# Attention: PSUM copied out at a slot's end, sums inverted later, projections on evenly spaced steps

## The edit

At step 1 of a slot VectorE copies the sums (`den`) and the values (`yv`) of the slot before out of PSUM in four copies. Units and the slot after next wait for the copies (`v_cp`) instead of the product (`v_y`). ScalarE takes Ln of `den` at step 3 and Exp at step 4, in place, 128 partitions at once; VectorE multiplies at step 5. The table of units is made by a function that puts the 20 projections of a pair at even distances over the steps from step 3 of each slot on; units of the last pair come up to two steps later.

```diff
-UNITS_AT = {
-    (0, 4): [("K", 0)],
-    (1, 4): [("K", 1)], (1, 6): [("K", 2)], (1, 8): [("K", 3)], (1, 10): [("K", 4)], (1, 12): [("K", 5)],
-    (2, 4): [("K", 6)], (2, 5): [("R", 0)], (2, 6): [("K", 7)], (2, 7): [("R", 1)], (2, 8): [("Q", 0)], (2, 9): [("R", 2)],
-    (2, 10): [("Q", 1)], (2, 11): [("R", 3)], (2, 12): [("Q", 2)], (2, 13): [("R", 4)], (2, 14): [("Q", 3)], (2, 15): [("R", 5)],
-    (2, 16): [("V", 0)], (2, 17): [("R", 6)], (2, 18): [("R", 7)], (2, 19): [("V", 1)], (2, 21): [("V", 2)],
-    (3, 4): [("R", 8)], (3, 5): [("V", 3)], (3, 6): [("R", 9)], (3, 8): [("R", 10)], (3, 9): [("V", 4)], (3, 10): [("R", 11)],
-    (3, 13): [("V", 5)], (3, 14): [("B", 0)], (3, 17): [("V", 6)], (3, 21): [("V", 7)],
-}
-LN_STEPS = {1: (7, 9, 11, 13), 2: (8, 12, 16, 20), 3: (8, 12, 16, 20)}
-WO_STEPS = {1: (4, 5, 6, 7, 8, 9, 10, 11), 2: (4, 6, 8, 10, 12, 14, 16, 18), 3: (4, 6, 8, 10, 12, 14, 16, 18)}
+def unit_steps():
+    at = {}
+    free = [(s, k) for s in range(4) for k in range(K0, S0[s + 1] - S0[s])]
+    main = [("K", i) for i in range(8)] + [("Q", i) for i in range(4)] + [("V", i) for i in range(8)]
+    row = 0
+    for i, key in enumerate(main):
+        p = (2 * i + 1) * len(free) // (2 * len(main))
+        at.setdefault(free[p], []).append(key)
+        if i < 12:
+            at.setdefault(free[p + ROW_LATER], []).append(("R", row))
+            row += 1
+    at.setdefault(free[len(free) * 3 // 4], []).append(("B", 0))
+    return at
+K0 = 3
+ROW_LATER = 4
+UNITS_AT = unit_steps()
+LN_STEPS = {1: (8, 10, 12, 13), 2: (9, 13, 17, 21), 3: (9, 13, 17, 21)}
+WO_STEPS = {1: (6, 7, 8, 9, 10, 11, 12, 13), 2: (6, 8, 10, 12, 14, 16, 18, 20), 3: (6, 8, 10, 12, 14, 16, 18, 20)}
...
 # TensorE, unit()
             if slot >= 1:
-                e.wait_ge(v_y, 2 * slot)
+                e.wait_ge(v_cp, slot)
 # TensorE, values(), k == 0
                 if slot >= 2:
-                    e.wait_ge(v_y, 2 * (slot - 1))
+                    e.wait_ge(v_cp, slot - 1)
 # ScalarE
-        def denominator(slot):
-            e.wait_ge(p_pv, slot // 4 * NST + S0[slot % 4 + 1])
-            if slot >= 1:
-                e.wait_ge(a_rl, slot)
-            e.activation(lnS[0:64, :], pa[slot % 2][64:128, 0:512], AF.Ln).then_inc(a_lnl, 1)
-            e.activation(lnS[64:128, :], pa[slot % 2][0:64, 512:1024], AF.Ln).then_inc(a_lnl, 1)
-            e.wait_ge(a_lnl, 2 * slot + 2)
-            if slot >= 1:
-                e.wait_ge(v_y, 2 * slot)
-            e.activation(rden[:, :], lnS[:, :], AF.Exp, scale=-1.0).then_inc(a_rl, 1)
+        def denominator_log(slot):
+            e.wait_ge(v_cp, slot + 1)
+            e.activation(den[:, :], den[:, :], AF.Ln).then_inc(a_lnl, 1)
+        def denominator_inverse(slot):
+            e.wait_ge(a_lnl, slot + 1)
+            e.activation(den[:, :], den[:, :], AF.Exp, scale=-1.0).then_inc(a_rl, 1)
...
-            if k == 1 and n > 1:
-                denominator(4 * j + s - 1)
+            if k == 3 and n > 3:
+                denominator_log(4 * j + s - 1)
+            if k == 4 and n > 4:
+                denominator_inverse(4 * j + s - 1)
 # VectorE
+        def copied(slot):
+            e.wait_ge(p_pv, slot // 4 * NST + S0[slot % 4 + 1])
+            if slot >= 1:
+                e.wait_ge(v_y, slot)
+            acc = pa[slot % 2]
+            e.tensor_copy(den[0:64, :], acc[64:128, 0:512])
+            e.tensor_copy(den[64:128, :], acc[0:64, 512:1024])
+            e.tensor_copy(yv[0:64, :], acc[0:64, 0:512])
+            e.tensor_copy(yv[64:128, :], acc[64:128, 512:1024]).then_inc(v_cp, 1)
         def weighted(slot):
             e.wait_ge(a_rl, slot + 1)
-            for hh in range(2):
-                e.tensor_tensor(y_sb[hh * 64:(hh + 1) * 64, j * TOK + s * 512:j * TOK + (s + 1) * 512],
-                                pa[slot % 2][hh * 64:(hh + 1) * 64, hh * 512:(hh + 1) * 512],
-                                rden[hh * 64:(hh + 1) * 64, :], ALU.mult).then_inc(v_y, 1)
+            e.tensor_tensor(y_sb[:, j * TOK + s * 512:j * TOK + (s + 1) * 512], yv[:, :], den[:, :], ALU.mult).then_inc(v_y, 1)
...
+            if k == 1 and n > 1:
+                copied(slot - 1)
             for x, (c, q0, w, c0) in enumerate(parts):
                 if k >= 8 * s:
                     ...          # mask of step n
             for key in units_at(j, s, k):
                 unit(slot, key)
-            if k == 2 and n > 2:
+            if k == 5 and n > 5:
                 weighted(slot - 1)
```

More of the change, by code:

```diff
@@ L238, in build_nc @@
     oL = (cur[0] + 63) // 64 * 64
-    lnS = place("lnS", [128, 512], F32)
-    rden = place("rden", [128, 512], F32)
+    den = place("den", [128, 512], F32)
+    yv = place("yv", [128, 512], F32)
     endA = cur[0]
@@ L356, in build_nc @@
     v_y = sem("v_y")
+    v_cp = sem("v_cp")
     v_z1 = sem("v_z1")
@@ L454, in unit @@
                 if i % 8 == 0:
-                    e.wait_ge(v_y, 2 * (4 * 7 + tt // 4 + 1))
+                    e.wait_ge(v_y, 4 * 7 + tt // 4 + 1)
                 for ic in range(8):
@@ L641, in scalar_program @@
                 moments(4 * (s - 1) + LN_STEPS[s].index(k))
-        denominator(4 * NPAIR - 1)
+        denominator_log(4 * NPAIR - 1)
+        denominator_inverse(4 * NPAIR - 1)
         for tt in range(12, 16):
@@ L804, in vector_program @@
                 normed(4 * (s - 1) + LN_STEPS[s].index(k))
+        copied(4 * NPAIR - 1)
         weighted(4 * NPAIR - 1)
```

## The computation

```python
# attention, B=4, S=4096, D=1024, 16 heads of 64
attn = einsum('bhqd,bhkd->bhqk', Q, K) * scale        # causal
y = einsum('bhqk,bhkd->bhqd', softmax(attn), V) @ W_O.T
x = layernorm(x + y)
# then a mixture of 8 experts, top 2, hidden 2816
x = layernorm(x + alpha * moe(rmsnorm(x)))
```

## Baseline

| | before |
|---|---|
| median of 3 executions | 2446.24 us (2444.61 to 2541.13) |
| the profiled execution, its own time | 2445.43 us |
| its span on the slowest core | 2443.8 us |
| spans of the 8 cores | 2425.5 to 2443.8 us |
| mean granted TensorE clock of the cores | 0.927 to 0.93 |
| busy: TensorE, ScalarE, VectorE | 87%, 37%, 30% |

### One profiled run, no edit

How to read it: one execution, slowest core, us unless ns; L and a number is a source line. 1 busy time by engine, 2 the same in 40 slices (tenths; PEclk the granted TensorE clock), 3 DMA queues, 4 the chain that set the end, 5 groups by cost and what they waited for, 6 DMA issues and landing times.

```text
span 2443.8 us, 43739 instructions; the slowest of 8 cores (2425.5 to 2443.8 us)
## 1 busy us (share of the span) xinstructions
PE 2129.7 (87%) x15292; PEld 1288.1 (53%) x15292; DVE 722.9 (30%) x1619; ACT 908.3 (37%) x1374; POOL 467.5 (19%) x513
## 2 busy tenths in 40 slices
PE   6898989898989988973999999999999999999900
PEld 3333424242423323452677777777777777777700
DVE  4332323233333325445122222222222222222234
ACT  0467676676767686620111111111111111111134
POOL 2120202121111200001232312323122232221031
PEclk9999999898999998975999999999999999999955
DMA  9236465565646343244039387492965929578098
GB/s 156 49 56 83 70 78 80 72 89 65 87 72 80 63 132 143 108 147 142 10 79 218 82 174 167 87 212 70 195 147 108 207 64 198 125 139 181 18 294 273
DMA packets 70623, 294.60 MB, mean 121 GB/s; under 512 B 31952, under 2 KB 32464, under 8 KB 55952
## 3 DMA queue, kind: packets, MB, share of 16 engines
q0 software_dynamic: 50832, 215.50, 49.7%
q1 hardware_dynamic: 19584, 76.30, 8.6%
HBM read 883.76 MB, written 91.75 MB: 399 GB/s over the span
## 4 chain that ended last, share of the span: by engine, by line
PE 78%; ACT 7%; issue 6%; DVE 4%; DMA 3%; another core or an unknown queue 1%; ACTq 0%; DVEq 0%; POOL 0%; SPq 0%; POOLq 0%
PE sc L561 15%; PE sc L558 15%; PE pa L573 10%; PE pa L412 8%; PE pa L490 8%; PE sc L470 6%; PE pa L422 5%; ACT pt L633 5%; PE sc L573 4%; PE pa L457 2%; DMA xr<-xres 2%; PE pa L447 2%; PE pa L430 1%; PE pa L441 1%; ACT lnS L602 1%
## 5 line engine op out<-in xcount | busy, mean ns | idle before, releaser
L633 ACT ACTIVATE pt<-sc,bnd 128x1024 bf16<-128x1024 f32 (+1 forms) x576 | 589.1, 1067 | 262.3 <-PE sc L470 257.2
L657 ACT ACTIVATE sil<-sc 128x256 f32<-128x256 f32 (+1 forms) x506 | 177.2, 352 | 979.3 <-PE sc L561 922.8
L558 PE MATMUL sc<-xt,gd 128*128 128x256 bf16 (+1 forms) x4048 | 461.6, 257 | 8.2 <-issue 8.2
L561 PE MATMUL sc<-xt,gd 128*128 128x256 bf16 (+1 forms) x4048 | 460.8, 257 | 1.3 <-issue 1.3
L991 DVE TENSOR_TENSOR hid<-sil,sc 128x256 bf16<-128x256 f32 (+1 forms) x506 | 191.0, 380 | 873.2 <-ACT sil L657 735.9
L558 PEld LDWEIGHTS sc<-xt,gd 128*128 128x128 bf16 x4048 | 357.0, 98 | 143.4 <-issue 11.8
L561 PEld LDWEIGHTS sc<-xt,gd 128*128 128x128 bf16 x4048 | 351.6, 98 | 35.1 <-issue 2.5
L490 PE MATMUL pa<-pt,vv 128*128 128x512 bf16 (+3 forms) x1280 | 351.1, 366 | 7.7 <-DVE pt L791 3.8
L573 PE MATMUL pa<-gd,hid 128*128 128x512 bf16 x1210 | 344.2, 379 | 0.0
L470 PE MATMUL sc<-qT,kT 64*128 64x512 bf16 (+3 forms) x1280 | 230.2, 371 | 81.9 <-ACT pt L633 77.2
L1100 POOL DMA_INDIRECT gd<-wgd,wdix x184 | 182.1, 990 | 607.4 <-PE pa L573 585.3
(11 more groups left out here) (190 smaller groups left out, 1148.9 us busy)
## 6 DMA issues: line engine op xcount, KB each, us to landing
wgdb<-wgd POOLq DMA_DIRECT2D x64, 768.0 KB, 15.7
ys<-ev SPq DMA_DIRECT2D x39, 512.0 KB
gd<-wgdb SPq DMA_DIRECT2D x11, 1536.0 KB, 13.4
xsb<-xw POOLq DMA_DIRECT2D x8, 1024.0 KB, 38.0
xot<-xo SPq DMA_DIRECT2D x16, 512.0 KB, 3.6
xres<-xh SPq DMA_DIRECT2D x16, 512.0 KB, 2.6
xr<-xres SPq DMA_DIRECT2D x16, 512.0 KB
out<-outsb SPq DMA_DIRECT2D x16, 512.0 KB, 6.6
```

What stands on the lines that cost most here:

```text
L558: e.matmul(o[:, 0:n], gu[hc // 2][:, w0 + dc * 128:w0 + (dc + 1) * 128], x[:, dc * n:(dc + 1) * n], start=(dc == 0), stop=(dc == 7))
L561: m = e.matmul(o[:, 256:256 + n], gu[hc // 2][:, w0 + D + dc * 128:w0 + D + (dc + 1) * 128], x[:, dc * n:(dc + 1) * n], start=(dc == 0), s ...
L633: e.activation(pt[n % 3].rearrange("p (h q) -> p h q", h=2)[:, :, 0:w], sc[n % 2].rearrange("p (h q) -> p h q", h=2)[:, :, 0:w], AF.Exp, s ...
L657: e.activation(sil[g % NSIL][:, 0:nn], pb[g % 3][:, 0:nn], AF.Silu).then_inc(a_sil, 1)
```

## Forecast, written ahead of the run

TensorE was taken to bound the attention. Seven pairs at 10 us give 70, the last pair 7 less 1.5, so the experts start about 75 us sooner: 2370 us, 8 times in 10 between 2335 and 2408.

## Timing with the edit

The edit saved 2.8% of the run time.

| | before | after |
|---|---|---|
| median | 2446.18 us | 2376.82 us |
| ratio, 95% interval | | 0.9716 [0.9694, 0.9738] |
| the profiled execution: span on the slowest core | 2443.8 us | 2374.7 us |
| mean granted clock of the cores | 0.927 to 0.93 | 0.943 to 0.946 |
| first matmul of the experts | 1156.38 us | 1085.33 us |

The kernel became faster by 2.8%. The experts start 71 us sooner in the profiled executions, and 69 us of that are left at the end.

What follows compares the result with a forecast made beforehand.

Steps and rivals of the forecast that it cites:

- The slot boundaries: Ends of slots 1 to 3: wait of 2.1 us becomes about 1.0, most of 1.6 us slow clock goes; 2.7 us each.
- The even spacing: Evenly placed projections take a further 2 us per pair out of steps without a unit, where ScalarE sets the pace.
- Slot 0: Little won: VectorE's four copies precede the mask of step 1, and that step's values wait about 1.8 us.
- The last pair: Last pair of the attention, full of other units: gives 7 us, less 1.5 us for the longer chain behind the last slot.
- the seven pairs: The attention's pairs before the last: 10 us saved per pair, 70 us over 7 pairs.
- the forecast saving of 75 us: At the end of attention: the unchanged expert stage starts about 75 us sooner.
- The way to the other side: Short first-step waits keep the clock falling, slot 0's late masks cost their savings: 5 us a pair, 2406 us; within 2%: 0.17.

## Review

### Why the prediction was right, and where its terms were off

**What was predicted and what came.** The prediction was 2370 us in a range of 2335 to 2408, faster by over 2% with a chance of 0.80. The median is 2376.82 us against 2446.18, 2.8% less.

**The main cause.** At each end of a slot ScalarE inverted the softmax sums between two score exponentials, at step 1 of the next slot, where TensorE had only scores and values to do, could be only two score buffers ahead and stood for about 2.1 us (1.8 in slot 0). Behind that its clock mostly fell to the lower level; in the boundary read for the prediction a projection took 3.47 us instead of 1.90. The change does the inversion at steps 3 and 4, close to a projection of 1.9 us at step 4 or 5, in which ScalarE catches up. Over seven pairs of heads this took 36.8 us of idle time from TensorE and 30.5 us of slow clock. That the place is the cause, and not the copies out of PSUM, shorter operations or their division, was shown by moving it back: with copies, table and the same 1.26 us of Ln and Exp kept, but at step 1, the kernel took as long as before (ratio 1.0001, interval 0.9956 to 1.0047). With Ln and Exp in one block at step 3 it kept most of the gain (ratio 0.9764).

**What makes the later place good** is shown in part. In the kernel with that block at step 3, TensorE did not stand where a projection ran beside the block, and stood 0.57 us where only a sum of squares of 0.38 us did. But at step 1 ScalarE also waits for the copies, 0.7 to 1.6 us each time, so its delay is 2.0 us and more instead of 1.3. Over about seven pairs TensorE's waits for ScalarE were 57.1 us there and 12.5 us with the block at step 3. ScalarE's waits for the copies sum to 24.4 us, so they make at most 24 of this difference of 45 us (an estimate, as if each of them reached TensorE in full), and the place beside the projections at least 20. What the two add by the clock stays open, and so does whether the later place could be had without the copies: no run took the sums out of PSUM at step 3.

**The slot boundaries: 2.7 us each for slots 1 to 3** (1.1 of wait and 1.6 of slow clock). Right in mechanism, and near in size. With the new handling of the sums alone, on the old table of projections, the kernel had a ratio of 0.9732, and slots 1 to 3 took 8.9 us less a pair, 3.0 each: TensorE's idle time fell by 1.7 us and its busy time, by the clock, by 1.3. The wait was undersized and the clock oversized, and the two errors nearly cancel. The clock is 1.0 in these slots.

**The even spacing: 2 us a pair**, out of steps without a projection, in which ScalarE sets the pace. It was added as a term of its own, and as such it failed: with the table alone the ratio was 0.9993 and a pair took 117.3 us instead of 116.9. With the sums already moved it is worth 1.4 us a pair, but 0.8 of these lie in slot 0, whose one projection the table leaves in its place and where only the clock was higher (0.82 instead of 0.75). Slots 1 to 3, where steps were filled, won 0.6 us together. This is the step that missed. That the whole came near 2 us in the changed kernel is in part luck; why the clock of slot 0 differs is not shown.

**Slot 0: nothing won, as the copies delay the mask.** Right. TensorE's wait for ScalarE was replaced by one of 2.08 us (1.8 were said) for a mask behind four copies of 0.69 us, and the slot still takes 11.2 us. With the first masks put ahead of copies the wait fell to 0.80 us and a pair took 1.6 us less.

**The last pair and the rest.** From the end of its slot 0 on, the last pair won 5.2 us (144.6 to 139.4) instead of 7, and the stretch from the end of attention to the experts' first matmul became 2.0 us longer (1.5 were said). The experts themselves took 2 us longer by the two traces, which the change doesn't explain and no run looked at. With the seven pairs at 67 us instead of 70, the forecast saving of 75 us became 69. The cores of one execution differ by 4 us at the end of attention, so of these sizes only that of the seven pairs is sure.

**The way to the other side** was thought to be waits in the first steps that keep the clock falling. It did not come in the changed kernel, whose waits at boundaries 1 to 3 are at most 0.74 us. It came when Ln and Exp were put at steps 1 and 2: a boundary with waits of 1.42 and 0.59 us, others with one of up to 2.3 us, and all but 0.3% of the gain lost.

### What to carry to other kernels

When two engines feed each other through two or three buffers, an extra operation on the engine that sets the pace is not priced by its length alone but by what the other one has to do meanwhile: put it where a long independent piece of work stands on the other engine, and where its own inputs are ready. A copy out of the contested buffer can pay if it allows such a later place, as other work then needn't wait for the late operation (not tried here without the copies); check which operations it then stands ahead of, here the masks of the short slot. And read the granted clock behind each wait: here it was almost half of the price.

### What the runs showed of the hardware

- **Waits and clock.** In the kernel before, a wait of TensorE of 2.1 us between otherwise dense matmuls was mostly followed by a stretch at the lower of its two levels (1.2 GHz; a projection of eight matmuls close behind the wait took 2.4 to 3.6 us instead of 1.9). Of the 15 slots 1 to 3 in five pairs, each with such a wait, 13 have a mean clock of 0.92 to 0.96 and two of 1.00. Behind the waits of 0.2 to 0.8 us in slots 1 to 3 of the changed kernel it did not fall. Where the first masks of slot 0 were put ahead of the copies, the mean clock of slot 0 is 0.82 in two pairs and 1.00 in three. Of two waits of 1.42 us, with Ln and Exp at steps 1 and 2, it fell behind the one that was followed by another of 0.59 us. The Trainium skill, "TensorE: Matmul & The Clock Gate", section "Why this matters for your kernels", warns of idle gaps between bursts of matmuls for this reason, but of longer ones than these; here 2.1 us were enough in 13 of 15 cases, and the measurement decides. The start of one of the two slots without a fall (timeline of the kernel before):

```profile
218.91 0.39 PE L470 MATMUL sc<-qT,kT 64*128 64x512 bf16 x2 [2.08 <-ACT pt L633]
220.36 1.89 PE L412 MATMUL pa<-xsb,wqkb 128*128 128x512 bf16 x8
```

- **A product beside GpSimd.** The product of values and inverted sums, both in SBUF, took 0.68 us alone and 1.53 us where it ran beside GpSimd's squares of K (1.04 us alone, 1.08 here); its mean was 0.95 us. The Trainium skill, "SBUF — State Buffer", section "SBUF: two separate sides", says that such a VectorE operation and a GpSimd one that reads SBUF hold a shared pair of ports in turn, each for its whole length. The trace agrees in the main: the product began 0.10 us behind the square and ended 0.55 us after it, a little sooner than its 0.68 us alone. At the end of slot 0 this is not free: the copies of the next slot begin only behind the product, and the first projection of slot 1 waits for the last of them, six times in seven pairs, 3.0 us in total. The rows of one such place in the changed kernel (timeline):

```profile
309.07 1.08 POOL L1083 TENSOR_TENSOR sq<-kT 128x512 bf16<-128x512 bf16 x1 [7.31 <-DVE kT L714]
309.17 1.53 DVE L781 TENSOR_TENSOR y_sb<-yv,den 128x512 bf16<-128x512 f32 x1
...
310.80 0.69 DVE L773 COPY den<-pa 64x512 f32<-64x512 f32 x1
...
314.05 1.89 PE L423 MATMUL pa<-xsb,wqkb 128*128 128x512 bf16 x8 [0.59 <-DVE yv L776]
```

- **Half the partitions, the same time.** A copy of 64x512 fp32 out of PSUM took 0.69 us, a cast of 128x512 out of PSUM 0.69 us too, so the four copies of a slot cost 2.8 us.
